# Products of zeros ahead of the stages of a recurrence on eight cores

### What is the reference?

```python
A = jnp.where(tri_lo_strict, kb @ jnp.swapaxes(k, -1, -2), 0.0)
inv = jax.scipy.linalg.solve_triangular(eye + A, jnp.broadcast_to(eye, A.shape), lower=True, unit_diagonal=True)
u = inv @ v
w = inv @ kb

def step(S, xs):
    qi, ki, ui, wi = xs
    attn = jnp.where(tri_lo, qi @ jnp.swapaxes(ki, -1, -2), 0.0)
    u_i = ui - wi @ S
    o = qi @ S + attn @ u_i
    return (S + jnp.swapaxes(ki, -1, -2) @ u_i, o)
```

### Which lines change?

A tile of zeros is made once. A helper puts a given number of bf16 products of it, 128 x 128 by 512 columns, into the PSUM bank that a stage has just opened; the stage's own products overwrite them. A table gives for each stage the number at step 0 and at the later steps. In the middle phase the stages of the recurrence have one each, but for solve0, solve1 and solve2. In the last phase turn_x and statsT have 4 and 2; they run at the steps 1, 3, 5 and 7 alone, so the first number of their pairs isn't used, and the bound of 6 steps leaves out the last of them.

```diff
+class Turning:
+    def __init__(self, pe, still, counts, steps):
+        self.pe, self.still, self.counts, self.steps = pe, still, counts, steps
+
+    def __call__(self, stage, s, bank):
+
+        first, later = self.counts.get(stage, (0, 0))
+        for _ in range(first if s == 0 else later if s < self.steps else 0):
+            self.pe.matmul(bank[:], self.still[:, 0:P], self.still[:], start=True, stop=True)
...
+        "still": ctx.enter_context(nc.sbuf_tensor("still", [P, BANK], BF16)),
...
+            pool.memset(k["still"][:], 0.0)
...
+BC_TURNING = {"taps": (16, 0), "made": (1, 1), "out": (1, 1), "xT": (1, 1), "kT": (1, 1), "turn_qk": (4, 1), "kS": (1, 1), "solve0": (0, 0), "carry1": (1, 1), "solve1": (0, 0), "carry2": (1, 1), "solve2": (0, 0), "carry3": (1, 1), "solve3": (1, 1), "o": (1, 1), "dS": (1, 1)}
+BC_TURNING_STEPS = 64
...
                 dst = open_bank(s, "kT")
+                turning("kT", s, dst)
                 pe.wait_ge(S["kn_ready"], seq(s))
...
                     dst = open_bank(s, f"carry{b}", f"solve{b - 1}")
+                    turning(f"carry{b}", s, dst)
                     for h in range(H):
...
+D_TURNING = {"turn_x": (16, 4), "statsT": (2, 2)}
+D_TURNING_STEPS = 6
...
                 dst = open_bank(s, "xT")
+                turning("turn_x", s, dst)
                 for lane in range(LANES):
```

More of the change, by code:

```diff
@@ L1492, in _ @@
             ident = k["ident"]
+            turning = Turning(pe, k["still"], BC_TURNING, BC_TURNING_STEPS)
             def open_bank(s, job, *read):
@@ L1510, in turn_x @@
                 dst = open_bank(s, "xT")
+                turning("xT", s, dst)
                 pe.wait_ge(x_in[s], 48)
@@ L1533, in gram @@
                 dst = [open_bank(s, "G0", "kT"), open_bank(s, "G1")]
+                turning("gram", s, dst[0])
                 for r in range(PAIRS):
@@ L1546, in turn_taps @@
                 dst = open_bank(s, "taps")
+                turning("taps", s, dst)
                 for n in range(K2):
@@ L1556, in make_matrix @@
                 dst = [open_bank(s, "made0"), open_bank(s, "made1")]
+                turning("made", s, dst[0])
                 if s == 0:
@@ L1578, in apply_filters @@
                 dst = open_bank(s, "out")
+                turning("out", s, dst)
                 for n in range(CH_PER_BANK):
@@ L1589, in turn_qk @@
                 dst = open_bank(s, "qkT")
+                turning("turn_qk", s, dst)
                 pe.wait_ge(S["kn_ready"], seq(s))
@@ L1599, in chain_gram @@
                 dst = [open_bank(s, "CG0", "qkT"), open_bank(s, "CG1")]
+                turning("cgram", s, dst[0])
                 for r in range(PAIRS):
@@ L1614, in k_state @@
                 dst = open_bank(s, "kS", "qkT")
+                turning("kS", s, dst)
                 for r in range(PAIRS):
@@ L1624, in stage @@
                     dst = open_bank(s, f"solve{b}", f"carry{b}" if b else "kS")
+                    turning(f"solve{b}", s, dst)
                     for h in range(H):
@@ L1647, in o_of @@
                 dst = open_bank(s, "o", f"solve{BLOCKS - 1}")
+                turning("o", s, dst)
                 for r in range(PAIRS):
@@ L1658, in new_state @@
                 dst = open_bank(s, "dS")
+                turning("dS", s, dst)
                 for r in range(PAIRS):
@@ L2279, in _ @@
             ident = k["ident"]
+            turning = Turning(pe, k["still"], D_TURNING, D_TURNING_STEPS)
             def open_bank(s, job, *read):
@@ L2306, in turn_stats @@
                 dst = open_bank(s, "statsT")
+                turning("statsT", s, dst)
                 pe.wait_ge(N["l2_ready"], seq(s))
@@ L2318, in base_of @@
                 dst = open_bank(s, "base", "xT")
+                turning("base", s, dst)
                 for m in range(C):
```

### Where does the old version spend its time?

One profiled execution on the slowest core, in us unless ns is written; L12 is line 12 of the kernel. 1 busy time (PEld: TensorE's weight loads), 2 busy tenths in 40 slices (PEclk: granted clock), 3 DMA queues, 4 the chain that ended last, 5 costly groups with the idle time before them and its releaser, 6 DMA issues. The chain is left out here.

```text
span 1030.7 us, 16721 instructions; the slowest of 8 cores (1016.7 to 1030.7 us)
## 1 busy us (share of the span) xinstructions
PE 840.7 (82%) x6088; PEld 695.5 (67%) x6088; DVE 580.9 (56%) x1803; ACT 394.8 (38%) x867; POOL 265.5 (26%) x472
## 2 busy tenths in 40 slices
PE   3787999988999756388779999999953459888887
PEld 2576887877878645377668888877841337777676
DVE  1467587768777644447842223233216888888620
ACT  1242354454634524254422122222113347566621
POOL 2012222221212200186000000000003577666440
PEclk9788999999999977555867555555555769999989
DMA  6100001011000101575398111011028312211000
GB/s 173 42 1 1 22 11 42 11 42 52 11 32 11 42 31 41 139 202 119 89 183 115 27 27 26 14 26 27 18 55 245 101 29 72 86 52 32 21 11 31
DMA packets 125281, 59.61 MB, mean 58 GB/s; under 512 B 84432, under 2 KB 124176, under 8 KB 124944
## 3 DMA queue, kind: packets, MB, share of 16 engines
q1 hardware_dynamic: 125200, 58.53, 22.4%
HBM read 38.59 MB, written 19.92 MB: 57 GB/s over the span
## 5 line engine op out<-in xcount | busy, mean ns | idle before, releaser
L409 POOL TENSOR_TENSOR a_shift<-a_mean_var,a_eps 128x2 f32<-128x2 f32 x32 | 6.5, 204 | 295.3 <-DVE a_mean_var L673 295.3
L1991 POOL MEMSET c_stats<- 128x128 f32 x4 | 0.6, 204 | 281.7 <-POOLq L1071 281.7
L690 DVE SCALAR_TENSOR_TENSOR a_cv<-a_raw,a_taps,a_cv 128x256 f32<-128x256 f32 x144 | 68.1, 544 | 8.2 <-ACT a_cv L556 7.4
L2356 PE MATMUL c_bank<-c_moe_xT,c_moe_w 128*128 128x256 f32 x256 | 60.0, 386 | 0.3 <-issue 0.3
L770 PE MATMUL a_bank<-a_w,a_hidden 128*128 128x256 f32 x256 | 57.4, 382 | 3.1 <-ACT a_hidden L538 3.1
L883 PE MATMUL a_bank<-a_turned,a_w 128*128 128x256 f32 x256 | 58.6, 388 | 1.3 <-ACT a_turned L494 1.3
L2373 PE MATMUL c_bank<-c_moe_w,c_moe_hidden 128*128 128x256 f32 x256 | 59.3, 386 | 0.0
L1950 POOL TENSOR_TENSOR c_stats<-c_l2sq,half 128x16 f32<-128x16 f32 x16 | 46.7, 2921 | 48.5 <-DVE c_l2sq L2148 48.5
L1472 DVE TENSOR_TENSOR i_z<-i_z,i_bank 32x256 f32<-32x256 f32 x48 | 20.2, 420 | 67.2 <-PE i_bank L1640 65.3
L770 PEld LDWEIGHTS a_bank<-a_w,a_hidden 128*128 128x128 f32 x256 | 48.0, 190 | 12.3 <-ACT a_hidden L538 6.1
L883 PEld LDWEIGHTS a_bank<-a_turned,a_w 128*128 128x128 f32 x256 | 49.3, 195 | 8.6 <-ACT a_turned L494 1.8
(11 more groups left out here) (301 smaller groups left out, 2014.9 us busy)
## 6 DMA issues: line engine op xcount, KB each, us to landing
c_moe_w<-in_moe_w SPq DMA_DIRECT2D x2, 2048.0 KB, 14.4
a_x<-in_x SPq DMA_DIRECT2D x8, 256.0 KB, 3.9
a_w<-in_w SPq DMA_DIRECT2D x2, 1024.0 KB, 10.0
scratch_xb<-a_xb SPq DMA_DIRECT2D x8, 256.0 KB, 2.2
scratch_q<-a_qkv_rows SPq DMA_DIRECT2D x8, 256.0 KB, 2.2
scratch_k<-a_qkv_rows SPq DMA_DIRECT2D x8, 256.0 KB, 2.5
scratch_v<-a_qkv_rows SPq DMA_DIRECT2D x8, 256.0 KB, 2.8
i_qk<-scratch_q SPq DMA_DIRECT2D x16, 128.0 KB, 2.9
```

Source lines behind the costliest of these rows:

```text
L690: ins = dve.scalar_tensor_tensor(cv[s][:, n, c], raw[s][:, n, c, j:j + TOK], taps[:, n, c, j:j + 1], cv[s][:, n, c], ALU.mult, ALU.add)
L2356: ins = pe.matmul(dst[:, n * TOK:(n + 1) * TOK], moe_w1[:, ch, m * P:(m + 1) * P], moe_xT[:, ch], start=(ch == 0), stop=(ch == C - 1))
```

### What were the times without the change?

| what | value |
|---|---|
| median of three runs | 1060.56 us (1037.41 to 1083.13) |
| the profiled execution | 1032.47 us, span 1030.7 us |
| cores in the profiled execution | 1016.7 to 1030.7 us, mean granted clock 0.785 to 0.808 |
| TensorE products, busy | 840.7 us (82%) |
| VectorE, busy | 580.9 us (56%) |
| ScalarE, busy | 394.8 us (38%) |
| GpSimd, busy | 265.5 us (26%) |

### Faster or slower?

The kernel now needs 3.5% less time.

The changed kernel took 1003.09 us (998.07 to 1020.8, 4 runs) against 1049.07 us (1037.41 to 1083.13, 4 runs) for the kernel before. The ratio is 0.9647 with a 95% interval of 0.9583 to 0.9711; it leaves out runs in which the cores of a die were held at a lower clock than the others, so it is not the quotient of the two medians. The profiled execution's slowest core has a span of 999.2 us against 1030.7 us. The mean granted clock of a core lay between 0.785 and 0.808 before and lies between 0.880 and 0.895 after.

What follows compares the result with a forecast made beforehand. The prediction took TensorE's lower clock (0.50) to bound the middle phase's chain. About 14 steps saving 3.7 us each take 52 us off about 1038 us, giving 986; a little added for longer runs makes 992 us, range 962 to 1042.

Steps and rivals of the forecast that it cites:

- The mechanism: Middle phase: added products lift TensorE's granted clock from 0.50, so a step takes some 10.9 us in place of 14.6.
- the stretch is bound by the clock: Middle phase's sixteen-step chain: TensorE nearly always busy at clock 0.50; a product group takes 1.81 us, 1.00 at full clock.
- The price of a product: Recurrence steps: one new product costs up to 0.48 us (lower clock) or 0.27 (full); eight cost 3.8 or 2.2.
- The step saving: Middle phase: about 14 steps at the lower clock save 3.7 us each, 52 us in all.
- the cost outside the steps of the recurrence: Products ahead of the chain cost perhaps 5 us; the last phase's 18, ahead of loads, give about as much back.
- The other side: Middle phase: thinly spread products don't lift the clock; 14 x 3.8 = 53 us added, about 1093 us; slower by over 2%: 0.20.

### Why was the prediction right in direction and range, and which terms were off?

The forecast was 992 us, counted as 52 us off some 1038 us with a little added; measured were 1003.09 us and a ratio of 0.9647 (0.9583 to 0.9711). The mechanism came out as forecast. That the total came so near owes something to luck, as some terms were off in opposite directions.

**The main cause is TensorE's clock in the recurrence.** Before the change it stood at 0.50 (1.2 GHz) for most of the recurrence, with a step of 14.58 us; with the products of zeros it stands at 1.00 (2.4 GHz) on all eight cores in every step but the first, beside which filters still run, and the last; a step takes 10.23 us, and the recurrence fell from 229.7 to 184.1 us, 45.6 us, as the mean of the cores. With the products of the recurrence taken out and all others left, the kernel took 1072.60 us (at the lowest 1060.06) against 1064.61 us (1051.54) for the kernel before the change in the same series. With the products of the recurrence alone it took 1022.14 us (1006.18) against the same 1064.61 us (1051.54). With as many products of 64 columns in place of 512 the clock stood at 0.50 in most steps, and such a step took 15.57 us.

That the stretch is bound by the clock was right: the forecast read it from a TensorE that never ran dry and from a group of products that took 1.81 us at the lower clock and 1.00 us at the full one. The Trainium skill ("TensorE: Matmul & The Clock Gate", What's actually happening) says that "the default state is throttled, and activity releases the throttle". Here the runs agree: with the products added the clock rose from 0.50 to 1.00. The busy share of a profile doesn't tell which level is granted: without products of zeros in the recurrence TensorE was busy for 19.93 of 20.00 us at 0.50, and with them for 19.18 of 20.00 us at 1.00.

**The price of a product was bounded too high.** The forecast put eight products at 2.2 us a step at the full clock and a step at 10.9 us. Without the products a step at 1.00 took 8.7 us, with them 10.2 to 10.3 us, so the eight cost about 1.6 us, 0.2 us each. In the trace the next group starts 0.22 us after a product of zeros at some stages and 0.32 us after it at others. The same page of the Trainium skill (section "Wait — 56ns, not 53.3ns?") gives 426.7 and 215.7 ns from start to start at 512 columns, at the lower and the full clock; the trace's 0.22 us at the full clock agrees.

**The step saving was applied to too many steps.** The forecast took 14 steps from 14.6 us. In the trace before, most steps took 14.6 us, but several a core took 12.2 to 12.3 us, where the clock rose for a moment, and the last ones 13.6 and 10.0 us. The 15 steps from the first product of dS to the last came to 203.4 us before, not 15 x 14.6 = 219 us, and to 153.3 us after. So, although a step at the lower clock fell further than forecast, the steps gave 50.1 us, near the 52 us because the two errors offset each other. The way from the first solve0 to the first product of dS grew by 4.5 us (26.3 to 30.8), so the whole recurrence gave 45.6 us.

**The step that failed is the cost outside the steps of the recurrence.** The forecast had perhaps 5 us ahead of it, as other engines set the pace there, and about as much given back by the last phase. The 16 products ahead of taps (the first stage of the filters) start when the taps have landed and hold the real products back by 4.9 to 6.4 us on the eight cores; the way from the first phase to taps grew from 10.4 to 17.3 us, and with these products gone it was 10.1 to 11.3 us again. From taps to the recurrence it took 105.0 us against 103.6 us, and 103.6 us again without products there. The last phase gave nothing back: it took 269.8 us against 267.0 us. Without its products it took 265.9 to 266.7 us on six of the cores, but 273.8 and 274.3 us on the other two, so what its products cost stays open.

**The first phase** ended 4.0 us later in the profiled execution of the changed kernel, which the forecast didn't count. Setting the tile of zeros delays its start by about 0.46 us (the first load is issued at 2.96 us in place of 2.49 to 2.50 us). The rest isn't explained by the change: with the same tile, three cores of the kernel with products in the recurrence alone began its last group at 412.6 to 414.4 us, as before the change (410.6 to 415.2 us).

**The other side**, products that are spread too thin to lift the clock, 53 us slower, didn't come about at 512 columns. (Its time was given as 1093 us; 1038 and 53 make 1091.) At 64 columns it did: a step at 0.50 took 15.57 us, 1 us more than without products.

### What carries over to other kernels?

Where a chain of small products keeps TensorE busy and the granted clock is still at its lower level, compare one group's duration at both levels: if it halves, the clock is the bound, and a few wide products of zeros in each step can pay for themselves (here 1.6 us a step bought a step of 10.2 us in place of 14.6 us). Put them where the clock has to hold, and not behind a wait for data ahead of a stage that others wait for, where 16 of them cost 5.76 us. Here the products in the recurrence alone brought the time to 0.957 to 0.960 of that before, so the others were not needed for the gain. Look at all cores, as the slowest one counts: a clock that holds on only some of them doesn't show in the time.

### What did the runs show of the hardware that was not expected?

The same queue of products has two lasting states. Where no products of zeros lay in the recurrence it ran up to seven steps in a row at 8.6 to 8.7 us and a clock of 1.00. Where they stopped halfway, two of eight cores ran on so to the end of the recurrence. The same steps on other cores, or later on the same core, took 14.6 us at 0.50, but for moments (12.2 us). Which steps a core lost it at differed from core to core within one execution; why it fell just there isn't settled by these runs. Products of zeros raise the clock too: eight a step, of 512 columns of bf16 zeros, lifted a core from 0.53 to 1.00 within two steps.
